# Preparing the mixing tables of a spectral filter: weighting, adding and turning on TensorE, with two loops interleaved

## What was changed

GpSimd no longer takes part, and `mix` is gone. ScalarE makes scaled identities `sid` (s and -s for each filter); TensorE multiplies `acc` by them, so that one pair of accumulating matmuls weights, adds or subtracts, and turns. The scale moves into the two copies out of PSUM. The maximum is a bound, |plus| + |minus| by filter times s, from reductions of `acc`. `acc`, `accu` and the fp16 tables become double, and the loop takes two V rounds behind each of the first three M tables. The reload for range n + 2 is issued ahead of the stores of range n. One more row of `diag` carries -s.

```diff
-        acc = sb("acc", [P, 2, KF, P])
-        accu = sb("accu", [P, LAGS, P])
-        mix = sb("mix", [P, 2, KA, P])
-        mhl = [sb("m" + n, [P, 2 * KA, P], F16) for n in ("hi", "lo")]
-        mx = sb("mx", [P, 4])
+        acc = [sb(f"acc{n}", [P, 2, KF, P]) for n in range(2)]
+        accu = [sb(f"accu{n}", [P, LAGS, P]) for n in range(2)]
+        mhl = [[sb("mhi0", [P, 2 * KA, P], F16), sb("mlo0", [P, 2 * KA, P], F16)],
+               [sb("mhi1", [P, 2 * KA, P], F16), yvs_all[:].bitcast(F16).rearrange("p (k e) -> p k e", e=P)]]
+        mk, mku, mkk = sb("mk", [P, 2, KF]), sb("mku", [P, LAGS]), sb("mkk", [P, KF])
+        mx, scale = sb("mx", [P, 4]), sb("scale", [P, NV])
...
+        ORDER = ((0, 1), (2, 3), (4, 5), ())
...
+            def store_v():
+                sp.wait_ge(S["v_read"], len(VCOPY))
+                for r in range(2):
+                    for n, part in enumerate((0, 0, 1)):
+                        sp.dma_start(vrows[r, KA * n:KA * n + KA], vhl[part][:, r, :]).then_inc(S["v_stored"], 16)
+
             for n in range(NV):
+                if n + 2 < NV:
+                    sp.wait_ge(S["acc_done"], n + 1)
+                    load(n + 2)
+                if n == NV - 1:
+                    store_v()
...
+            def values(w):
+                if w == 0:
+                    pe.wait_ge(S["yvt_in"], 64)
+                    pe.wait_ge(S["g2_in"], 16)
+                    pe.wait_ge(S["yv_act"], 4)
+                    pe.wait_ge(S["yv_dve"], 4)
+                else:
                     pe.wait_ge(S["v_read"], VREADS[w])
-                for f in fs:
+                for f in VROUND[w]:
...
+            def tables(n):
                 pe.wait_ge(S["mx_ready"], n + 1)
                 pe.transpose(ps[7][0:1, 0:P], mx[:, 0:1], ident[:]).then_inc(S["mxt"], 1)
                 pe.wait_ge(S["mrow_ready"], n + 1)
                 pe.matmul(ps[0][:, 0:1], ones[0:1, :], mrow[0:1, 0:1], start=True, stop=True).then_inc(S["gmax"], 1)
-                pe.wait_ge(S["m_scaled"], n + 1)
-                flat = mix[:].rearrange("d r k e -> d (r k) e")
+                if n == 0:
+                    pe.wait_ge(S["sid_ready"], 2 * KF)
                 for w in range(NTB):
                     at = NTB * n + w
                     if at >= 2:
                         pe.wait_ge(S["mt_read"], at - 1)
                     for q in range(4):
-                        mm = pe.transpose(TB[at % 2][:, P * q:P * q + P], flat[:, 4 * w + q, :], ident[:])
+                        r, k = divmod(4 * w + q, KA)
+                        out = TB[at % 2][:, P * q:P * q + P]
+                        if k < KF:
+                            pe.matmul(out, acc[n % 2][:, 0, k, :], sid[:, 0, k, :], start=True, stop=False)
+                            mm = pe.matmul(out, acc[n % 2][:, 1, k, :], sid[:, r, k, :], start=False, stop=True)
+                        elif r and k > KF:
+                            mm = pe.matmul(out, zero[:], ident[:], start=True, stop=True)
+                        else:
+                            mm = pe.matmul(out, accu[n % 2][:, 1 if r else 2 * (k - KF), :], ident[:], start=True, stop=True)
                     mm.then_inc(S["mt_done"], 1)
+
+            for n in range(NV):
+                tables(n)
+                for w in ORDER[n]:
+                    values(w)
...
+            act.wait_ge(S["both_ready"], 1)
+            for n in range(2):
+                for k in range(KF):
+                    act.activation(sid[:, n, k, :], ident[:], ACT.Copy, scale=both[:, 1 + n, k:k + 1])\
+                        .then_inc(S["sid_ready"], 1)
...
             for n in range(NV):
-                if n:
-                    act.wait_ge(S["m_stored"], 64 * n)
+                if n >= 2:
+                    act.wait_ge(m_stored[n % 2], 64 * (n // 2))
+                act.wait_ge(S["m_scaled"], n + 1)
                 for w in range(NTB):
                     at = NTB * n + w
                     act.wait_ge(S["mt_done"], at + 1)
-                    act.copy(mhl[0][:, 4 * w:4 * w + 4, :].rearrange("e k d -> e (k d)"), TB[at % 2][:])\
-                        .then_inc(S["mt_hi"], 1)
-
-        @block.gpsimd
-        def _(pool):
-
-            pool.wait_ge(S["both_ready"], 1)
-            for n in range(NV):
-                pool.wait_ge(m_in[n % 2], 48 * (n // 2 + 1))
-                for s_ in range(2):
-                    pool.tensor_tensor(pp[n % 2][:, s_], pp[n % 2][:, s_],
-                                       both[:, 1, :].unsqueeze(2).to_broadcast([P, KF, P]),
-                                       ALU.mult).then_inc(S["pp_scaled"], 1)
...
+            def accumulate(n):
+
+                v.wait_ge(m_in[n % 2], 48 * (n // 2 + 1))
+                if n >= 2:
+                    v.wait_ge(S["mt_done"], NTB * (n - 1))
+                w = wts[:, n:n + 1]
+                a2, p2 = acc[n % 2][:].rearrange("d s k e -> d (s k e)"), pp[n % 2][:].rearrange("d s k e -> d (s k e)")
+                u2, m2 = accu[n % 2][:].rearrange("d k e -> d (k e)"), mu[n % 2][:].rearrange("d k e -> d (k e)")
+                if n == 0:
+                    ch.then(v.tensor_scalar(a2, p2, w, None, ALU.mult))
+                    v.tensor_scalar(u2, m2, w, None, ALU.mult).then_inc(S["acc_done"], 1)
+                else:
+                    b2, w2_ = acc[1 - n % 2][:].rearrange("d s k e -> d (s k e)"), accu[1 - n % 2][:].rearrange("d k e -> d (k e)")
+                    ch.then(v.scalar_tensor_tensor(out=a2, in0=p2, scalar=w, in1=b2, op0=ALU.mult, op1=ALU.add))
+                    v.scalar_tensor_tensor(out=u2, in0=m2, scalar=w, in1=w2_, op0=ALU.mult, op1=ALU.add)\
+                        .then_inc(S["acc_done"], 1)
+                ch.wait()
+                v.wait_ge(S["acc_done"], n + 1)
+                ch.then(v.tensor_reduce(mk[:], acc[n % 2][:], AX.X, ALU.max, apply_absolute_value=True))
+                ch.link(v.tensor_reduce(mku[:], accu[n % 2][:], AX.X, ALU.max, apply_absolute_value=True))
+                ch.link(v.tensor_tensor(mkk[:], mk[:, 0], mk[:, 1], ALU.add))
+                ch.link(v.tensor_tensor(mkk[:], mkk[:], both[:, 1, :], ALU.mult))
+                ch.then(v.tensor_reduce(mx[:, 1:2], mkk[:], AX.X, ALU.max))
+                ch.link(v.tensor_reduce(mx[:, 2:3], mku[:], AX.X, ALU.max))
+                if n:
+                    v.wait_ge(S["mxt"], n)
+                v.tensor_tensor(mx[:, 0:1], mx[:, 1:2], mx[:, 2:3], ALU.max).then_inc(S["mx_ready"], 1)
+
+            def scaling(n):
+
+                v.wait_ge(S["mxt"], n + 1)
+                v.tensor_reduce(mrow[0:1, 0:1], ps[7][0:1, 0:P], AX.X, ALU.max).then_inc(S["mrow_ready"], 1)
+                v.wait_ge(S["gmax"], n + 1)
+                ch.link(v.tensor_scalar(mx[:, 3:4], ps[0][:, 0:1], TINY, None, ALU.max))
+                ch.link(v.reciprocal(mx[:, 1:2], mx[:, 3:4]))
+                ch.then(v.tensor_scalar(mgain[:, n:n + 1], mx[:, 3:4], 1.0 / (M_SCALE * V_SCALE), None, ALU.mult))
+                v.tensor_scalar(scale[:, n:n + 1], mx[:, 1:2], M_SCALE, None, ALU.mult).then_inc(S["m_scaled"], 1)
+                ch.wait()
+                v.wait_ge(S["m_scaled"], n + 1)
+
+            def lower(n):
+                if n == 1:
+                    v.wait_ge(S["yv_stored"], 32)
+                for w in range(NTB):
+                    at = NTB * n + w
+                    v.wait_ge(S["mt_hi"], at + 1)
+                    v.scalar_tensor_tensor(out=mhl[n % 2][1][:, 4 * w:4 * w + 4, :].rearrange("e k d -> e (k d)"),
+                                           in0=TB[at % 2][:], scalar=scale[:, n:n + 1],
+                                           in1=mhl[n % 2][0][:, 4 * w:4 * w + 4, :].rearrange("e k d -> e (k d)"),
+                                           op0=ALU.mult, op1=ALU.subtract).then_inc(S["mt_read"], 1)
+
+            def values(at):
+                for c, (w, r, b, a, n) in enumerate(VCOPY):
+                    if w == at:
+                        v.wait_ge(S["v_hi"], c + 1)
+                        v.scalar_tensor_tensor(out=vhl[1][:, r, a:a + n], in0=VB[2 * r + b][0:KA, 0:n], scalar=V_SCALE,
+                                               in1=vhl[0][:, r, a:a + n], op0=ALU.mult, op1=ALU.subtract)\
+                            .then_inc(S["v_read"], 1)
+
+            accumulate(0)
...
-            def accumulate(n):
-
-                v.wait_ge(S["pp_scaled"], 2 * n + 2)
-                w = wts[:, n:n + 1]
-                a2, p2 = acc[:].rearrange("d s k e -> d (s k e)"), pp[n % 2][:].rearrange("d s k e -> d (s k e)")
-                u2, m2 = accu[:].rearrange("d k e -> d (k e)"), mu[n % 2][:].rearrange("d k e -> d (k e)")
-                if n == 0:
-                    ch.then(v.tensor_scalar(a2, p2, w, None, ALU.mult))
-                    v.tensor_scalar(u2, m2, w, None, ALU.mult).then_inc(S["acc_done"], 1)
-                else:
```

(98 more changed lines are left out.)

## The computation

```python
U_plus  = causal_conv(phi, u)          # by FFT, K = 16 filters
U_minus = sgn * causal_conv(phi, u * sgn)
s = sigma ** 0.25
out  = einsum('btkd,k,kde->bte', U_plus,  s, M_phi_plus[i])
out += einsum('btkd,k,kde->bte', U_minus, s, M_phi_minus[i])
for j in range(3):                     # lags
    out += shift(u, j) @ M_u[i][j]
outs.append(out)                       # i-th range: the first T / (1, 2, 4, 8) tokens
...
y = sum(outs[i] * weights[i])          # weights: straight-through softmax of log_weights + gumbel
```

## Baseline

| what | us |
|---|---|
| median of 3 runs (range) | 4363.82 (4348.81 to 4811.8) |
| the profiled execution's time / its span | 4344.82 / 4342.9 |
| first instruction of the tables stage on VectorE | about 2276 |
| copies of yv done; gathered rows used by TensorE | 2311.6; 2328.55 |
| V rounds, six, from first matmul to last low part | 2328.5 to 2367.0 |
| M tables 0, 1, 2, 3 on VectorE | 2367.0, 2401.1, 2450.4, 2500.3 to 2527.3 |
| nine rounds of turning in table 3 | 2514.7 to 2527.3 |
| first matmul of the forward stage | 2563.16 |
| granted clock: tables' turning 2511 to 2527 | 0.50 |
| granted clock: V round 2342 to 2348 | 0.72 |
| granted clock: forward stage 2563 to 2568, 2568 to 2573 | 0.56, 1.00 |
| granted clock: strips 2100 to 2110 | 1.00 |

### One profiled run, no edit

The page is one execution under the profiler, slowest core; times in us unless marked ns, Lnnn a source line. Parts: engine busy times, 40 slices in busy tenths (PEclk is TensorE's granted clock), DMA queues, the critical chain, the costliest instruction groups (busy, mean ns, idle before and its releaser), DMA issues. The chain is left out here.

```text
span 4342.9 us, 147303 instructions
## 1 busy us (share of the span) xinstructions
PE 3582.0 (82%) x60425; PEld 2655.2 (61%) x60425; DVE 2760.6 (64%) x9374; ACT 2494.0 (57%) x4718; POOL 447.7 (10%) x646
## 2 busy tenths in 40 slices
PE   3899999999999999999953244999999799979767
PEld 2667767767677667677743112777777577756532
DVE  5456767667667767667654433777777577757631
ACT  3466666666666665666621123777777577757531
POOL 2001001001001001001001100111111011111100
PEclk9589999999999999999965566999999899989875
DMA  5000000000000000000004367232333433353469
GB/s 200 10 14 25 13 24 24 13 24 24 12 24 24 12 24 24 12 24 24 6 24 97 86 214 174 68 77 69 78 71 80 85 73 74 75 92 72 86 162 289
DMA packets 258998, 283.20 MB, mean 65 GB/s; under 512 B 130029, under 2 KB 196221, under 8 KB 252341
## 3 DMA queue, kind: packets, MB, share of 16 engines
q1 hardware_dynamic: 258433, 276.06, 25.0%
q0 software_dynamic: 32, 0.00, 0.0%
HBM read 156.90 MB, written 119.11 MB: 64 GB/s over the span
## 5 line engine op out<-in xcount | busy, mean ns | idle before, releaser
L1759 DVE COPY cm_W<-cm_ring 128x512 f32<-128x512 f32 x1472 | 956.3, 693 | 288.5 <-PE cm_ring L1628 274.8
L1718 ACT COPY cm_W<-cm_ring 128x512 f32<-128x512 f32 x1472 | 932.9, 700 | 324.2 <-PE cm_ring L1628 323.0
L1648 PE MATMUL cm_Zp<-cm_W,cm_X 128*16 128x128 f32 x23552 | 814.6, 275 | 32.2 <-issue 31.7
L1648 PEld LDWEIGHTS cm_Zp<-cm_W,cm_X 128*16 128x16 f32 x23552 | 582.4, 97 | 129.3 <-issue 47.2
L603 PE MATMUL st_psF<-k_w2T,st_h 128*128 128x128 f32 x4096 | 604.6, 295 | 4.4 <-DVE st_y L857 4.4
L603 PEld LDWEIGHTS st_psF<-k_w2T,st_h 128*128 128x128 f32 x4096 | 521.8, 201 | 76.7 <-issue 63.8
L1628 PE MATMUL cm_ring<-cm_V,cm_M 54*128 54x128 f16 x11776 | 510.0, 220 | 61.5 <-DMA cm_M<-mrows 45.5
L1628 PEld LDWEIGHTS cm_ring<-cm_V,cm_M 54*128 54x128 f16 x11776 | 346.9, 95 | 254.5 <-issue 205.7
L789 DVE CUSTOM_DVE_ANT_0 st_Sm<-st_psS,k_mask 128x196 f32<-128x196 f32 x1024 | 308.6, 358 | 266.4 <-PE st_psS L522 83.3
L688 ACT COPY st_PT<-st_psT 98x512 f32<-98x512 f32 x512 | 298.5, 583 | 299.3 <-PE st_psT L538 298.1
L538 PE MATMUL st_psT<-k_ident,st_Pr 128*98 128x128 f32 x2048 | 354.8, 300 | 76.3 <-ACT st_PT L688 63.1
(11 more groups left out here) (299 smaller groups left out, 4268.9 us busy)
## 6 DMA issues: line engine op xcount, KB each, us to landing
iv_y<-yinv SPq DMA_DIRECT2D x32, 768.0 KB, 16.6
cm_Y<-y_bins SPq DMA_DIRECT2D x46, 512.0 KB, 3.9
zd<-cm_Zs SPq DMA_DIRECT2D x184, 128.0 KB, 4.0
cm_Zt<-zd SPq DMA_DIRECT2D x46, 512.0 KB, 3.6
yinv<-cm_Yi SPq DMA_DIRECT2D x46, 512.0 KB, 2.9
y_bins<-fw_y SPq DMA_DIRECT2D x32, 512.0 KB
st_strip<-xn_pad SPq DMA_DIRECT2D x32, 490.0 KB, 3.6
cm_M<-mrows SPq DMA_DIRECT2D x48, 288.0 KB
```

The source lines that it names most:

```text
L1648: mm = pe.matmul(Zp[32 * j:32 * j + 16, s // 4, P * (s % 4):P * (s % 4) + P], X[unit % 2][:, n, r, 1 - w:3 - w].rearrange("d v s b -> d (v ...
L1718: act.copy(w_part(r, 2 * k + n, 1), ring[n][:, 1, :].rearrange("d (s c) -> d c s", c=2 * BINS))\
L1759: v.tensor_copy(w_part(r, 2 * k + n, 0), ring[n][:, 0, :].rearrange("d (s c) -> d c s", c=2 * BINS))\
```

## On the chip

New time over old: 0.9836, so faster.

The changed kernel took 4285.62 us (median of 4 runs, 4277.62 to 4293.28); the kernel before took 4361.4 us in the runs beside it (its four runs now). The medians differ by 76 us. The ratio is 0.9836 with a 95% interval of 0.9804 to 0.9867, so 1.6% less. (One of the four runs of the kernel before, 4811.8 us, was disturbed and is left out of the ratio; without it the medians differ by 73 us.)

The account below looks back on a forecast made before the run. The whole kernel was taken to wait for table preparation, VectorE leading, in one stage of about 250 us. Three turns of 44 us and a last table of 23 end it 57 us earlier: from 4357 to 4300 us, range 4265 to 4340.

Parts of the forecast that it names:

- the sum: Tables stage: start near 2315.5, three turns 132 us, last table 23; end near 2471 instead of 2527, 57 us earlier.
- both waits for GpSimd: Tables stage, VectorE: its two waits of 18.20 us for GpSimd behind a reload go.
- the gather would be covered: Start of the tables stage: the new work overlaps TensorE's 17.78 us wait for the gathered rows.
- V rounds be partly hidden: Loop of the tables stage: two V rounds per turn, partly hidden, take 9 us.
- TensorE would reach full clock after a round or two: Table matmuls: busy without a gap, a round takes about 2.0 us at full clock, 3.5 at half.
- a table last about 21 us: TensorE's rounds for one table: about 21 us instead of 11.5.
- The forecast rival: Tables: half clock, 4 us rounds, 36 us a table, 4 us more load waits a turn; 4375 us, no chance given.
- the turn of the loop: Tables stage: table 21, accumulate with maximum 11, two V rounds 9, scale 2.5, together 44 us; three are 132.
- The last table: End of the tables stage, after three turns of the loop: 23 us.
- The delay of the yv copies: Start of the tables stage: the first accumulation delays these copies by about 4 us, so tables start near 2315.5.
- the old rounds: Table rounds in the kernel before: 11.5 us a table, 1.26 us for a round of four k.

## Afterwards

### Why the prediction was right

The prediction was a gain of about 57 us, to 4300 us with a range of 4265 to 4340, and at 0.83 a change within 2%. Measured were 4285.6 us, 76 us less than the 4361.4 of the kernel before (ratio 0.9836, 0.9804 to 0.9867), and the stage in which the tables are made became 75.1 us shorter. The direction, the range and the likeliest class held; the gain was a third larger than the sum, and most of the difference lies in one term, below.

**The main cause is that the stage no longer stands still.** The tables stage fell from 264.3 to 189.2 us, measured from the load of `phi` to the load of `u`, and the trace divides the 75.1 us as follows (before, after, difference):

| part of the stage | before | after | us |
|---|---|---|---|
| start to the end of the yv copies | 35.8 | 37.1 | +1.3 |
| wait for the gathered rows, nothing else running | 16.9 | 0 | -16.9 |
| VectorE waiting for GpSimd behind a reload | 36.6 | 0 | -36.6 |
| six V rounds on VectorE's path | 38.5 | 25.9 | -12.6 |
| four M tables without those waits | 123.8 | 115.6 | -8.2 |
| last low part to the next stage's load | 12.8 | 10.7 | -2.1 |

The two waits and the overlap of the V rounds are 66.1 of the 75.1 us. With the old arithmetic kept, and only the order of work changed (all but the first sum, which stayed behind the yv copies), the kernel took 4289.76 us (ratio 0.9843) and the stage 203.0 us: 61.3 of the 75.1 us without moving one pass to TensorE.

**That both waits for GpSimd would go was right, and they are the largest part of the gain,** though the prediction gave no reason for it. The kernel before with nothing changed but the place of the reload, ahead of the stores, took 4317.72 us (ratio 0.9918), and its stage was 37.2 us shorter, against 36.6 us of waits. But the early reload is not needed for that in the changed kernel: with the reload put back behind the stores it took 4287.97 us and the stage 188.1 us. There GpSimd's 7.2 us are gone and the reader stands behind the table, so that even the late reload lands in time. With V rounds first and the reload late, the new arithmetic, with the first sum still ahead of the yv copies, shortened the stage by 44.9 us (ratio 0.9882). The two cures, 61.3 and 44.9 us alone, overlap in 31.1 us. An estimate from the table above explains both figures: order without the arithmetic removes 36.6, 16.9 and 12.6 us and loses 6.0 us to GpSimd (below), 60.1 in all; arithmetic without the order removes 36.6 us and the 9.0 us of the other three rows, 45.6 in all.

**That the gather would be covered, and V rounds be partly hidden, was right.** With the V rounds first again, the changed kernel took 4314.96 us and its stage 31.7 us more; the rows of 16.9 and 12.6 us above are 29.5 of it.

**That TensorE would reach full clock after a round or two, and a table last about 21 us, was right.** The first three tables open at a granted clock of 0.50 and are at 1.00 after about 6 us without a gap, the last one after about 4; a round of four blocks then takes 1.8 us, and the tables took 21.2, 21.2, 21.2 and 19.8 us. In the kernel before the clock stayed at 0.50 in the turning of tables 0, 2 and 3, with TensorE busy for 71% of it (8.96 of 12.6 us in table 3). In table 1 it rose on the way, and eight transposes took 1.26 us instead of 1.97 (TensorE before, then a window with the granted clock as the third number from the end):

```profile
2440.95 1.97 PE L1250 MATMUL sp_ps<-k_ident,sp_mix 128*128 128x128 f32 x8 [0.67 <-DVE sp_mlo L1394]
2445.98 1.26 PE L1250 MATMUL sp_ps<-k_ident,sp_mix 128*128 128x128 f32 x8 [0.92 <-DVE sp_mlo L1394]
```

```profile
2446.00:2448.00 2.00, 1.24 (x8) 0.82 (x8) 1.23 (x3) 1.17 (x2) 0.00 (x0) 0.99 0.00 0
```

The Trainium skill, "TensorE: Matmul & The Clock Gate", section "Part 4: PE-mode transpose", says that full clock does not engage for transposes, which are not counted as busy in the same way. These rows differ from it, and so does the kernel before with the early reload alone, where five of table 0's rounds of four transposes took 0.66 us each instead of 1.11. The measurement decides: transposes did run at full clock here. What keeps the clock low in most of the old tables is not shown; they differ from the new ones in their gaps as well as in the kind of instruction, and no run here had transposes without gaps. The forecast rival, half clock throughout with 36 us for a table, did not come.

**The step that was mis-sized is the turn of the loop: 44 us forecast, 41.0, 41.0 and 39.7 measured.** It was summed as 21 (the table's nine rounds), 11 (accumulation with maximum), 9 (two V rounds) and 2.5 (scale), which is 43.5, rounded up to 44. Measured, a table with its scale takes 21.2 us and not 23.5. A round at full clock takes 1.8 us instead of the 2.0 assumed, and the scale hardly adds to it: only the copies need it now, and TensorE starts on the first round 0.84 us after VectorE starts on the scale (2324.32, 2323.48). The three turns took 121.7 us instead of 132: 7.0 us of that are tables with their scale, 1.8 the other two terms, 1.5 the rounding. The last table was put at 23 us and took 19.8. The delay of the yv copies was put at 4 us and was 1.3, since the first load landed 1.7 us earlier and the first sum with its maximum took 8.5 us, most of it in time that VectorE had spent waiting for TensorE. Together these make 16 us. Another 2.1 us were saved between the last low part and the next stage's load (12.8 to 10.7 us), which the sum left as they were; that makes the 18 us between the 57 forecast and the 75.1 measured. All of these terms erred to the same side: the forecast held without errors that cancelled.

**What the sum implied, but did not say, is that a table with its accumulation got no shorter.** Without the waits it took 31.1 us before (49.3 from table 1 to table 2 less 18.2) and 31.9 after (2364.50 to 2396.44). VectorE lost 12.1 us of passes for each table and was given 5.7 us of maximum with its small operations (it had been 4.95 inside the 12.1); the nine rounds take 20.4 us (2324.32 to 2344.75) instead of 12.5 (2388.68 to 2401.20 in table 0). The prediction had put the old rounds at 11.5. The 8.2 us that the four tables gained come from the first table, whose sum and maximum moved into the idle time ahead of it. With one matmul of each pair left out, so that the tables lack the plus part of each filter, the round fell to 1.36 us and the stage by another 20.0 us, so it is TensorE's pairs of matmuls that eat up what VectorE lost.

The whole stage is 13.8 us longer with the old arithmetic in the new order than in the changed kernel. 6.0 us of that are VectorE passes that lasted longer beside GpSimd (below). No run divides the rest. In the trace its largest item is the first sum with its maximum, which stood behind the yv copies there (2326.15 to 2339.53) and stands ahead of them in the changed kernel; that is a matter of order too, so 61.3 us may be less than the order of work is worth. By the timed runs alone (0.9843 and 0.9836) the two kernels are the same.

### What to carry to other kernels

Before work is moved from a busy engine to another, look at what that engine waits for: here three moved lines, a load issued ahead of stores that do not concern it, were worth 36 us, and the order of work alone 61 of the 75 us of the stage. Gains that remove the same wait do not add up, so each part has to be undone in the final kernel as well as done alone in the first one. When spans of single executions are compared, compare the stage that changed: the untouched first 2276 us varied by up to 31 us between executions, against an effect of 76.

### What was not expected of the hardware

- VectorE and GpSimd hinder each other on SBUF operands. In the kernel with the new order and the old arithmetic, a VectorE pass over 384 elements took 3.95 us instead of 0.60 and one over 4608 elements 4.38 instead of 2.61, both begun within the 9.39 us in which GpSimd scaled the reload (7.17 when alone); a third, of 4096 elements, took 3.21 instead of 2.33 as it met the end of another GpSimd pass. The Trainium skill, "SBUF — State Buffer", section "SBUF: two separate sides", calls the port pair that the two share an exclusive lock, held for a whole instruction. The trace agrees: a pass of 0.6 us stood for 3.4 us more, about one GpSimd instruction (3.6 us each). In the changed kernel GpSimd does nothing in the stage, and that hazard is gone.
